# Moving the split of two weight pieces from GpSimd to VectorE at a phase change

## The edit

The split of pieces 2 and 3 goes from GpSimd to VectorE, so that VectorE makes all five lo parts. VectorE's order becomes: piece 0, the last evacuation of the attention's transposes, `normalise`, piece 1, `x2_lo`, pieces 2 and 3, `x1_plus_bias`, and the low-rank piece. GpSimd has nothing to do there but the layer norm's power of -1/2.

```diff
             rstd2_of(0, 0)
-            for i in (2, 3):
-                hi, lo, raw = wb_piece(i)[1]
-                pool.wait_ge(wbhi_ok[i], 1)
-                nc.gpsimd.tensor_tensor(lo, raw, hi.bitcast(F32), ALU.subtract).then_inc(wblo_ok[i], 1)
...
             residual(0, 0, pj)
             p_evac(B - 1, NKV - 1, 0)
             p_evac(B - 1, NKV - 1, 1)
-            normalise(0, 0)
             wb_lo(0)
             p_evac(B - 1, NKV - 1, 2)
+            normalise(0, 0)
             wb_lo(1)
+            x2_lo(0, 0)
+            wb_lo(2)
+            wb_lo(3)
             x1_plus_bias(0, 0)
-            x2_lo(0, 0)
             wb_lo(WB_LB)
             dve.wait_ge(iota_ok, E)
```

## What the kernel has to compute

```python
x = x + tanh(g_xattn[0]) * xattn(layernorm(x), ctx, ctx, Wq, bq, Wk, bk, Wv, bv, Wo, bo)   # 32 query heads, 8 kv heads
x = x + tanh(g_ffn[0])   * ffn(layernorm(x), gate_w, base_w, base_b, lora_A, lora_B)

def ffn(x, ...):
    logits = einsum('bsd,ed->bse', x, gate_w)                # 8 experts, the best 2 of them
    weights, selected = top_k(logits, 2);  weights = softmax(weights)
    result = einsum('bsd,od->bso', x, base_w) + base_b
    low = einsum('bsd,erd->ebsr', x, lora_A)                 # rank 16
    return result + 2.0 * einsum('ebsr,eor,bse->bso', low, lora_B, w_full)
```

## The kernel as it stood

| what | value |
|---|---|
| time, median of 3 runs (range) | 1015.51 us (1015.1 to 1016.6) |
| span of the profiled execution | 1013.0 us |
| busy share of the span: TensorE, VectorE, ScalarE, GpSimd | 97%, 65%, 43%, 29% |
| TensorE's idle time before the first matmul of the first `ffn` (after it VectorE `x2_lo`, L1147) | 8.83 us |
| TensorE's last matmul before that idle time (PE L606, from 597.27 us) | 1.07 us |
| ScalarE's `x2_hi(0, 0)` (two instructions, from 596.94 us) | 1.09 us |
| VectorE `normalise(0, 0)`, from 589.14 us | 0.80 us |
| VectorE `p_evac` f = 2, from 592.35 us | 0.68 us |
| VectorE `x2_lo(0, 0)` (two instructions, from 605.85 us) | 1.27 us |
| VectorE `wb_lo(WB_LB)`, from 607.04 us | 1.21 us |
| VectorE `x_plus_bias(0, 1)`, from 608.18 us | 1.21 us |
| VectorE `residual(0, 1)`, first start to last start | 609.42 to 612.09 us |
| VectorE `route(0, 0)`, first start, and start and length of its last instruction | 614.09 us; 616.22 us, 0.29 us |
| VectorE `x1_plus_bias(0, 1)` (L1141), the same operation with GpSimd idle, from 618.92 us | 1.22 us |
| TensorE: transpose of `low` starts; first transpose of the next 128 rows starts | 618.10 us; 623.87 us |

### Its profile

How to read it: one execution, slowest core, us unless ns; L and a number is a source line. 1 busy time by engine, 2 the same in 40 slices (tenths; PEclk the granted TensorE clock), 3 DMA queues, 4 the chain that set the end, 5 groups by cost and what they waited for, 6 DMA issues and landing times.

```text
span 1013.0 us, 20708 instructions
## 1 busy us (share of the span) xinstructions
PE 978.9 (97%) x7248; PEld 890.3 (88%) x7248; DVE 655.2 (65%) x1308; ACT 432.2 (43%) x1377; POOL 292.6 (29%) x197
## 2 busy tenths in 40 slices
PE   6899999999999999999998869999999999999997
PEld 6889989999999899899987649999999999999997
DVE  4687786786877867868767795444555544445443
ACT  4466666666666666666667751011111100111100
POOL 2554444444444444444444460000000000000000
PEclk7999999999999999999999989999999999999999
DMA  9442523424325234243264721111111111111111
GB/s 307 142 108 67 157 74 87 148 76 128 109 64 157 71 86 145 78 125 112 62 198 143 276 102 63 62 54 50 49 56 62 51 52 62 62 62 62 62 42 42
DMA packets 87173, 99.26 MB, mean 98 GB/s; under 512 B 12385, under 2 KB 78049, under 8 KB 86625
## 3 DMA queue, kind: packets, MB, share of 16 engines
q1 hardware_dynamic: 87136, 98.78, 31.7%
HBM read 50.50 MB, written 16.78 MB: 66 GB/s over the span
## 4 chain that ended last, share of the span: by engine, by line
PE 87%; DVE 4%; SPq 3%; DMA 2%; ACT 2%; issue 2%; POOL 0%; DVEq 0%; ACTq 0%
PE pj L564 17%; PE sc L625 15%; PE pj L726 13%; PE tb L592 10%; PE kvb L726 7%; PE sc L580 6%; PE pvb L606 5%; PE kvb L534 4%; PE kvb L530 4%; SPq L332 2%; PE pj L742 2%; PE tb L708 1%; DMA W_raw<-wq 1%; DVE Wb_lo L1008 1%; PE pj L625 1%
## 5 line engine op out<-in xcount | busy, mean ns | idle before, releaser
L466 POOL TENSOR_TENSOR prob<-prob,rinv 128x1024 f32<-128x1024 f32 x128 | 242.4, 1893 | 297.6 <-DVE rinv L1004 297.6
L791 ACT ACTIVATE prob<-sc,negmax 128x256 f32<-128x256 f32 x512 | 237.4, 477 | 161.7 <-DVE negmax L990 161.4
L990 DVE TENSOR_REDUCE negmax<-sc 128x2 f32<-128x512 f32 x256 | 164.4, 681 | 60.2 <-PE sc L580 60.2
L564 PE MATMUL pj<-xnT,W_hi 128*128 128x256 f32 x1024 | 194.4, 289 | 2.9 <-POOL W_lo L471 1.4
L564 PEld LDWEIGHTS pj<-xnT,W_hi 128*128 128x128 f32 x1024 | 158.1, 190 | 5.6 <-DVE xnT L982 2.8
L625 PE MATMUL sc<-W_hi,yhl 128*128 128x512 f32 x480 | 154.6, 398 | 0.3 <-ACT prob L791 0.3
L564 PE MATMUL pj<-xnT,W_lo 128*128 128x256 f32 x512 | 145.0, 283 | 0.0
L726 PE MATMUL pj<-Wb_hi,x2T 128*128 128x386 f32 x512 | 136.6, 342 | 0.0
L592 PE MATMUL tb<-ident,prob 128*128 128x128 f32 x1024 | 132.9, 273 | 0.0
L998 DVE COPY probT<-tb 128x512 f32<-128x512 f32 x192 | 124.7, 677 | 7.0 <-PE tb L592 6.9
L592 PEld LDWEIGHTS tb<-ident,prob 128*128 128x128 f32 x1024 | 115.2, 140 | 1.1 <-issue 0.4
(11 more groups left out here) (112 smaller groups left out, 1456.0 us busy)
## 6 DMA issues: line engine op xcount, KB each, us to landing
Qstack<-Qhl SPq DMA_DIRECT2D x384, 64.0 KB, 2.0
xb<-x SPq DMA_DIRECT2D x16, 512.0 KB, 5.6
ctxb_raw<-ctxT SPq DMA_DIRECT2D x16, 512.0 KB, 4.4
yT_scratch<-y_sb SPq DMA_DIRECT2D x64, 128.0 KB, 1.8
yraw<-yT_scratch SPq DMA_DIRECT2D x16, 512.0 KB, 4.6
x<-x SPq DMA_DIRECT2D x16, 512.0 KB, 3.3
out<-x SPq DMA_DIRECT2D x16, 512.0 KB, 2.6
Kstack<-Khl SPq DMA_DIRECT2D x192, 32.0 KB, 1.9
```

What stands on the lines that cost most here:

```text
L466: nc.gpsimd.tensor_tensor(p, p, rinv[:, s % 2, qc, :].rearrange("p (g o) -> p g o", o=1) .to_broadcast([P, G, T]), ALU.mult).then_inc(pn_o ...
L564: last = nc.tensor.matmul(pj[m % 2][:, 0:T], W1[w][:, k, m * P:(m + 1) * P], xnT[:, h, k, :], start=k == 0 and w == HI and h == HI, stop=k ...
L791: last = nc.scalar.activation(prob[:, 2 if qc else s % 2, g, :], sc[f % 2][:, i * T:(i + 1) * T], ACT.Exp, bias=negmax[:, s % 2, qc, g:g + 1],
L990: nc.vector.tensor_reduce(negmax[:, s % 2, qc, 2 * pair:2 * pair + 2], sc[f % 2][:].rearrange("p (g k) -> p g k", g=2), axis=AX.X, op=ALU.max,
```

## On the chip

Change in run time: -0.41%.

| | before | changed |
|---|---|---|
| time, median (range) of 6 runs each | 1015.38 us (1014.29 to 1017.12) | 1012.36 us (1010.23 to 1012.71) |
| span of the profiled execution | 1013.0 us | 1008.8 us |
| the profiled execution's own time | not recorded | 1010.63 us |

The ratio is 0.9959, 95% interval 0.9946 to 0.9973: the changed kernel is faster, by 2.7 to 5.5 us. The profiled execution is one of the two shorter runs; the other four took 1012.1 to 1012.7 us, and no trace shows where they spent the 2 us more.

A forecast was written before the change was run, and what follows sets the result against it. VectorE was taken to set the end at the phase change. The first column group comes 9.3 us earlier; VectorE's queue before route leaves 5.6 us of that, for 1010.0 us, range 1008.6 to 1012.9 us.

The forecast's parts named there:

- The main cause: Phase change: VectorE's piece 1 (6.97 us) and addition (6.08) are held up beside GpSimd's 14.63 us of splits.
- The step that missed: TensorE's 3.5 us wait for route: whether its clock falls was left open; it had fallen after about 3.8 us before.
- The likeliest case: TensorE's wait for route: 5.6 us of gain stay, with TensorE as busy as before from there, for 1010.0 us.
- second case: TensorE's wait for route: the clock falls and about 2.7 us go again, for 1012.6 us.
- The rival: TensorE's clock falls in the gaps between pieces and again waiting for route: 1015.2 us; chance of within 0.2% 0.07.

## Looking back

### Why the prediction was right, and where it missed

**The main cause: VectorE was held up by GpSimd.** The prediction said that VectorE's split of piece 1 (6.97 us) and its addition (6.08 us) were long because GpSimd made two splits beside them (14.63 us), and that both would shrink. Right: without GpSimd's splits they took 2.57 and 1.22 us, 9.3 us less in sum, and the first ffn started 8.27 us earlier, counted from an instruction that comes just ahead of the phase change. With all splits on VectorE and the addition left in front of x2_lo the first ffn started as early (10.92 us after that instruction, 10.91 in the changed kernel) and the kernel took 1009.55 us (0.9945 of the kernel before, 0.9926 to 0.9963). With the order changed and GpSimd still splitting, the kernel took 1013.68 us (0.9987, 0.9972 to 1.0002): no clear gain, and the first ffn came 1.20 us earlier.

**They take turns, one whole instruction at a time.** In the kernel before the addition started at 599.84 us, GpSimd's last split ended at 604.84 and the addition at 605.92, about one addition's time later. With the new order and GpSimd still at work, its last split ended at 603.17 us and piece 1 at 605.60, about the 2.56 us later that such a split takes alone; normalise took 5.10 us instead of 0.80, while an evacuation from PSUM kept its 0.68 us. (The profile's ends of GpSimd's instructions are rough, so the turns are read from both runs.) DMA traffic is not the cause: piece 1 was held in the kernel before while the DMA share was 0.00 (594 to 599 us), and in the changed kernel the split from 601.27 us took 2.57 us beside a DMA share of 0.81 to 0.98. The wait stands in the profile as VectorE's busy time, not as idle time; a look at the same instruction elsewhere shows it. The Trainium skill, page "SBUF — State Buffer", section "Who interferes with whom", says that a VectorE instruction with two SBUF inputs, or in a two-port performance mode, and a GpSimd instruction that reads SBUF exclude each other for a whole instruction, and that a VectorE instruction with at most one SBUF input outside those modes is not touched. The trace agrees: splits and additions with both inputs in SBUF were held, the PSUM evacuation was not. Normalise fits this if it ran in such a mode, which no run here shows.

**VectorE's queue took back 3.2 us.** The prediction said that the second column group would end before route, as VectorE had the addition, the low-rank piece, x_plus_bias and residual in front of it. Right: route started at 610.04 us (predicted 610.0), `low` was transposed at 612.46 (predicted 612.5), and TensorE waited 3.0 us (predicted 3.5). The second group started 8.85 us earlier than before (predicted 9.3), the transpose of `low` 5.67 us (predicted 5.6): 3.18 us are lost there. With route put ahead of x_plus_bias and residual that wait vanished, and the next rows' transposes came 8.8 us earlier than before instead of 4.25.

**The step that missed: the clock.** The likeliest case, 1010.0 us, assumed that TensorE's clock would stay up through the wait, and the fall was kept as a second case at a price of 2.7 us. It fell, from 1.00 of full speed to 0.50 (1.2 GHz), between about 612.1 and 615.5 us. The prediction compared the wait of 3.5 us with the 3.8 us after which the clock had fallen in the kernel before; here it fell some 2.7 us after TensorE had stopped, in a wait of 3.0 us. Its price was 1.42 us: from the transpose of `low` to the next o_half 7.98 us instead of 6.56. With TensorE kept busy in the wait by 24 transposes that nobody reads, the clock stayed up and the stretch took 6.62 us. So the gain in the trace was 8.85 - 3.18 - 1.42 = 4.25 us, not 5.6. The price was too high because 2.7 us was the whole loss of a group that started at half clock and had over 5 us of it; here TensorE worked only some 3 us at half clock.

**The median.** 1012.36 us lies in the range (1008.6 to 1012.9), near its upper end and near the 1012.6 us of the second case. That nearness is in part luck: in the trace the clock's fall cost 1.4 us and not 2.7, and the profiled execution, with that fall in it, took 1010.63 us. What made four of the six runs some 2 us longer than it is not settled.

**The rival.** The way to no gain, a clock that falls in the gaps between the pieces and again in the wait for route, came half true: through the gaps of 0.57 and 1.16 us the granted clock stayed at 1.00, and in the wait for route it fell.

**On top of the move, the new order earned nothing.** It put the addition behind x2_lo and so into the queue in front of route. With all five pieces on VectorE and normalise and the addition in their old places, route came 1.1 us earlier, and the next o_half 0.97 us earlier than in the changed kernel. That is read from the traces; the intervals of the two ratios (0.9926 to 0.9963 and 0.9946 to 0.9973) overlap. With GpSimd still splitting, the new order alone brought the next o_half 2.24 us earlier in the trace, with no clear gain in the times.

### What to carry to other kernels

When a VectorE instruction is several times longer than its twin of the same shape, look at what GpSimd does in that stretch before blaming the order: work moved to a second engine need not run in parallel with the first. Here VectorE's splits, additions and normalise took turns with GpSimd's splits, and only the evacuation from PSUM ran beside them. And when a wait at the head of a chain is removed, follow the chain to the next consumer: here the first ffn came 8.3 us earlier and only 4.25 us reached the end, since the engine that took the work over also makes what TensorE needs next, and TensorE's clock fell in the wait for it.

### What the hardware showed that was not expected

Normalise, a tensor_scalar with one SBUF operand of full size, was held up by GpSimd as the two-input instructions were: 5.10 us instead of 0.80 when it was put behind the first split with GpSimd still at work.

The clock also fell behind a shorter wait. With all splits on VectorE and normalise and the addition in their old places, TensorE's wait for route was 1.86 us (waits of 0.57 and 1.15 us stood earlier). The clock still fell, in the stretch from 612 to 613 us, when TensorE had been at work again for over 1 us, and the granted clock was 0.50 from 613 to 615 us. With all splits on VectorE, the new order and 24 added transposes in that wait, the waits were 0.57, 1.15 and 0.37 us and the granted clock stayed at 1.00. The Trainium skill, page "TensorE: Matmul & The Clock Gate", part 1 on the clock gate, says that the clock follows how busy TensorE has been recently; these runs agree.
